# A block's twelve TensorE operand addresses, worked out together at its head

## The edit

The ring positions of a block are multiplied out to bytes once, the rings are seen as bytes, and all twelve operands of a block (four one-hots, four high and four low row parts) are described ahead of the products. `pe.lower_ap` has the registers of an operand's address computed at that place in the program, `pe.compute_val` those of a wait's value. The one-hots' and high parts' addresses stand ahead of the wait on `onehot_ready`, the low parts' between it and the wait on `rows_ready`. The eight products, their operands and their order are the same.

```diff
--- before.py
+++ after.py
@@ -12,6 +12,7 @@
 BF16 = mybir.dt.bfloat16
 I32 = mybir.dt.int32
 F16 = mybir.dt.float16
+U8 = mybir.dt.uint8
 
 P = 128
 PARTS = 3
@@ -128,6 +129,9 @@
         resid = sb("resid", [P, NT, D])
         gath = sb("gath", [P, RING, PARTS * D + 2], BF16)
         onehot = sb("onehot", [P, RING, P], BF16)
+        ROW_BYTES, HOT_BYTES = (PARTS * D + 2) * 2, P * 2
+        gath_bytes = gath[:].rearrange("p r d -> p (r d)").bitcast(U8)
+        onehot_bytes = onehot[:].rearrange("p r n -> p (r n)").bitcast(U8)
 
         dst_f = sb("dst_f", [P, PADDED])
         idx_ring = sb("idx_ring", [P, 2, HALF_TILES], I32)
@@ -942,17 +946,29 @@
                     mm(agg_lo[:, 0:1], zeros[:], ones_bf[:, 0:1], start=True, **free)
 
                 def block_products(b, last_block=False):
-                    base = pe.snap((b % RING_BLOCKS) * GROUP)
-                    pair = pe.snap(((b + w) % RING_BLOCKS) * GROUP)
-                    pe.wait_ge(onehot_ready, b + w + pe_base[layer][0])
-                    pe.wait_ge(rows_ready, b + pe_base[layer][1])
+                    base = pe.snap((b % RING_BLOCKS) * (GROUP * ROW_BYTES))
+                    pair = pe.snap(((b + w) % RING_BLOCKS) * (GROUP * HOT_BYTES))
+                    hots_at, rows_at = b + w + pe_base[layer][0], b + pe_base[layer][1]
+                    hots = [onehot_bytes[:, bass.ds(pair + j * HOT_BYTES, HOT_BYTES)].bitcast(BF16)
+                            for j in range(GROUP)]
+                    high = [gath_bytes[:, bass.ds(base + j * ROW_BYTES, 4 * D)].bitcast(BF16) for j in range(GROUP)]
+                    lows = [gath_bytes[:, bass.ds(base + (j * ROW_BYTES + 4 * D), 2 * lo_cols)].bitcast(BF16)
+                            for j in range(GROUP)]
+                    for at in (hots_at, rows_at):
+                        pe.compute_val(at)
                     for j in range(GROUP):
-                        oh = onehot[:, bass.ds(pair, GROUP), :][:, j:j + 1, :]
-                        tile_rows = gath[:, bass.ds(base, GROUP), :][:, j:j + 1, :]
+                        pe.lower_ap(onehot_bytes[:, bass.ds(pair + (j * HOT_BYTES + HOT_BYTES - 2), 2)].bitcast(BF16))
+                    for operand in high:
+                        pe.lower_ap(operand)
+                    pe.wait_ge(onehot_ready, hots_at)
+                    for operand in lows:
+                        pe.lower_ap(operand)
+                    pe.wait_ge(rows_ready, rows_at)
+                    low = agg[p][:, 0:D] if layer else agg_lo[:, 0:lo_cols]
+                    for j in range(GROUP):
                         flags = ends if last_block and j == GROUP - 1 else free
-                        mm(agg[p][:, 0:2 * D], oh, tile_rows[:, :, 0:2 * D], start=False, **flags)
-                        low = agg[p][:, 0:D] if layer else agg_lo[:, 0:lo_cols]
-                        last = mm(low, oh, tile_rows[:, :, 2 * D:2 * D + lo_cols], start=False, **flags)
+                        mm(agg[p][:, 0:2 * D], hots[j], high[j], start=False, **flags)
+                        last = mm(low, hots[j], lows[j], start=False, **flags)
                     return last
                 for k, (begin, end) in enumerate(sub_spans(pe, first, shared, parts)):
                     if 0 < k <= len(between):
```

## The computation

```python
def _sage_layer(x, src, dst, inv_deg, W_self, W_neigh, b):
    agg = jax.ops.segment_sum(x[src], dst, num_segments=N_NODES)
    mean = agg * inv_deg[:, None]
    return x @ W_self + mean @ W_neigh + b
h = relu(_sage_layer(layernorm(x), ...)); h = relu(_sage_layer(h, ...)); h = _sage_layer(h, ...)
x = x + h
x = x + ffn(layernorm(x))   # the half of the nodes with the highest router weight: w2(gelu(w1(x))) * weight
```

## The kernel as it stood

| | |
|---|---|
| time, median of 3 runs | 5509.95 us (5494.56 to 5515.96) |
| span of the profiled execution | 6674.4 us |
| PE busy, PE weight load busy | 4538.9 us (68%), 2870.7 us (43%) |
| POOL busy | 3592.2 us (54%) |
| DVE busy, ACT busy | 2474.3 us (37%), 1087.1 us (16%) |
| DMA | 1057.15 MB, mean 158 GB/s |

### One profiled run, no edit

One profiled execution on the slowest core, in us unless ns is written; L12 is line 12 of the kernel. 1 busy time (PEld: TensorE's weight loads), 2 busy tenths in 40 slices (PEclk: granted clock), 3 DMA queues, 4 the chain that ended last, 5 costly groups with the idle time before them and its releaser, 6 DMA issues.

```text
span 6674.4 us, 106521 instructions
## 1 busy us (share of the span) xinstructions
PE 4538.9 (68%) x21019; PEld 2870.7 (43%) x21020; DVE 2474.3 (37%) x6444; ACT 1087.1 (16%) x2645; POOL 3592.2 (54%) x3790
## 2 busy tenths in 40 slices
PE   0465566657897775567776656664788988778884
PEld 0122223225775442244552222321566765556664
DVE  7244444443333332112222223332333344444446
ACT  6000111111112120000000000110111232223331
POOL 0544454435554665666666666656666555655551
PEclk9667777778998887788897777776889998899997
DMA  9334444445665554566665555554555654444445
GB/s 305 111 112 122 127 136 138 118 116 179 206 216 151 152 151 142 164 188 192 202 196 147 145 151 153 154 143 141 175 183 187 195 153 128 139 130 137 132 133 185
DMA packets 569508, 1057.15 MB, mean 158 GB/s; under 512 B 145479, under 2 KB 377875, under 8 KB 559827
## 3 DMA queue, kind: packets, MB, share of 16 engines
q0 software_dynamic: 241920, 743.42, 39.1%
q10 hardware_dynamic: 213078, 267.53, 11.7%
q1 hardware_dynamic: 114429, 45.18, 2.6%
HBM read 907.18 MB, written 148.63 MB: 158 GB/s over the span
## 4 chain that ended last, share of the span: by engine, by line
PE 31%; issue 28%; another core or an unknown queue 11%; DVEq 10%; DVE 9%; POOL 4%; ACT 3%; DMA 2%; ACTq 1%; SPq 0%; POOLq 0%
PE agg L953 10%; POOL gath L726 4%; PE y L1043 3%; PE agg L955 3%; PE hid L1033 2%; PE y L785 2%; PE lo L955 2%; PE hid L889 2%; PE lo L889 2%; PE count_ps L889 2%; DVEq L1315 2%; DVEq L1335 2%; DVEq L1450 1%; DVE onehot L1315 1%
## 5 line engine op out<-in xcount | busy, mean ns | idle before, releaser
L726 POOL DMA_INDIRECT gath<-table,idx_ring x3780 | 3590.7, 950 | 2947.8 <-issue 1280.6
L953 PE MATMUL agg<-gath,onehot 128*128 x4896 | 2055.3, 448 | 1173.0 <-issue 865.0
L953 PEld LDWEIGHTS agg<-gath,onehot 128*128 x4896 | 531.3, 109 | 1961.8 <-issue 1663.0
L955 PE MATMUL agg<-gath,onehot 128*128 x3264 | 993.6, 304 | 134.9 <-issue 129.0
L1315 DVE TENSOR_TENSOR onehot<-count_ps,dst_f 128x512 f32 x607 | 419.7, 691 | 1500.9 <-remote 706.0
L1322 DVE TENSOR_SCALAR onehot<-iota_row,window_base,dst_f 128x128 f16 x1324 | 342.4, 331 | 981.6 <-remote 344.2
L955 PE MATMUL lo<-gath,onehot 128*128 x1632 | 536.9, 329 | 36.8 <-issue 34.9
L1043 PE MATMUL y<-w_sb,hidT 128*128 128x256 f32 x1568 | 406.5, 417 | 115.0 <-ACT hidT L1947 92.8
L955 PEld LDWEIGHTS agg<-gath,onehot 128*128 x3264 | 343.2, 105 | 326.8 <-issue 240.6
L1033 PE MATMUL hid<-featT,w_gnn 128*128 128x128 f32 x3136 | 400.3, 285 | 58.1 <-issue 57.5
L1033 PEld LDWEIGHTS hid<-featT,w_gnn 128*128 128x128 f32 x3136 | 383.4, 200 | 80.1 <-issue 71.6
(11 more groups left out here) (204 smaller groups left out, 4412.0 us busy)
## 6 DMA issues: line engine op xcount, KB each, us to landing
dense<-counts_dram ACTq DMA_DIRECT2D x75, 1024.0 KB
gath<-table,idx_ring POOLq DMA_INDIRECT x3780
table<-split ACTq DMA_DIRECT2D x194, 192.0 KB
dense<-rows_f ACTq DMA_DIRECT2D x72, 512.0 KB
counts_dram<-dense ACTq DMA_DIRECT2D x16, 1600.0 KB, 8.4
rows_f<-y ACTq DMA_DIRECT2D x194, 128.0 KB
table<-gath ACTq DMA_DIRECT2D x24, 768.0 KB, 8.4
xb<-x ACTq DMA_DIRECT2D x97, 128.0 KB
```

The costliest lines, as they stand in the source:

```text
L726: g.indirect_dma_start(gath[:, j, 0:PARTS * D], None, table[layer][:, :], bass.IndirectOffsetOnAxis(ap=idx_ring[:, h, i:i + 1], axis=0)).t ...
L953: mm(agg[p][:, 0:2 * D], oh, tile_rows[:, :, 0:2 * D], start=False, **flags)
L955: last = mm(low, oh, tile_rows[:, :, 2 * D:2 * D + lo_cols], start=False, **flags)
```

## Forecast, written ahead of the run

It took TensorE's issue and GpSimd's gather to bound the kernel in turn. About 75 us gained from inner gaps, less 35 us for more address operations, left 40 us off 5510 us: 5470 us, range 5360 to 5600.

## On the chip

New time over old: 0.9976, so close to no change.

The changed kernel takes 5494.1 us (median of 20 runs), the kernel before 5507.5 us (20 runs): a ratio of 0.9976, 95% interval 0.9967 to 0.9984. It is faster by 13 us, 0.24%.

A forecast was written before the change was run, and what follows sets the result against it.

The forecast's parts named there:

- the gaps inside a block: Between a block's products on TensorE: about 310 us of idle gaps, 180 us on the path, half gained, about 75 us unprofiled.
- The 145 us for the first products: Gaps before the first products of tiles two to four: somewhat less than the second products' 164 us, about 145 us.
- The share of the path: TensorE's work and issue were given 59% of the chain, which left 180 us of about 310 us of inner gaps.
- the gather's pace of 5.0 us a block: On GpSimd: a four-tile block's gathers cost about 5.0 us, more than its products take.
- The number of operations: Address operations on TensorE: twelve a block against nine, three more at 74 ns, 270 us in all, 35 us exposed.
- The strongest way to the other side: At block heads: twelve operations uncovered, 0.9 us each block, 1100 us in all, a tenth on the path, giving 5620 us.
- the address work would run while a block waits: At block heads: address work put ahead of the two waits runs while one-hots or rows are missing; no separate size given.
- A change within 0.5%: Outcome for the whole kernel's time: chance 0.20, beside 0.54 for faster and 0.26 for slower by over 0.5%.

## Review

### Why the prediction was wrong

**What the change gains, and where.** The main cause of the 13 us is a shorter step from the end of a wait to a block's first product, and it counts in the first layer only. In the kernel before, two address operations (143 and 60 ns by the median) came between the wait for the rows and the first product; in the changed kernel they are done before the wait. In layer 0 the median time from the word that the rows had landed to the product's start fell from 0.35 to 0.05 us, and from the word on the one-hots from 0.46 to 0.15 us. The layer's last low product came 15 to 22 us earlier in the three traces with the new block in it or with its first addresses early. With all address work bundled but put behind the waits the kernel took 5504.8 us, 0.9996 of the kernel before (0.9985 to 1.0006), so bundled work gains nothing when it stands there. With only the first tile's addresses ahead and the rest between the products again it took 5484.5 us, 0.9970 (0.9958 to 0.9982), so the early first addresses are enough for the whole gain. The Trainium skill, "Perfetto Trace Analysis", section "Sequencer Loop", says that engine instructions are pushed to a queue and wait there, while control instructions are executed by the sequencer itself. By that rule register work costs only where it finds the queue empty. The trace agrees: the tiles are 0.33 us apart with and without the seven operations between the products (51 to 79 ns each), and the two behind the wait delay the first product.

**Layers 1 and 2 gain nothing.** GpSimd starts a gather every 1.25 us, and 2520 of them make 3150 us of the 3309 us that the two layers take. In layer 0 its 1260 gathers make 1575 us of the 1908 us between the first and the last product, and they wait 343 us for products to free their slots, so a shorter step of TensorE counts there. With the change in layer 0 alone the kernel took 5491.3 us (0.9975 of the kernel before, 0.9965 to 0.9984), with it in layers 1 and 2 alone 5505.2 us (1.0001, 0.9992 to 1.0010). Leaving the low part's product out of those two layers, 964 us of TensorE's busy time, brought only 34 us. The Trainium skill's "Perfetto Trace Analysis", section "GPSIMD Engine Instruction", advises to time such instructions by the spacing of their starts rather than by the reported duration. Here the two are 1.25 and 0.95 us, and the 65% busy that the profile has for GpSimd hides that it is the pacemaker.

**The step that failed: the gaps inside a block.** The prediction took about 310 us of gaps between a block's products, from rows of an execution that was some 1170 us slower than the timed ones, put 180 us of them on the path and let half be gained, 75 us after scaling. In an execution of the normal length the second products' issue gaps are 26 us, not 164 us, and a block's products are already packed. The term that was to bring the gain had nothing to take. A slower execution was scaled down by one factor (5510/6674), but it was not slower by one factor: register operations that take at most 0.17 us took up to 1.4 us in it, 643 of 11016 took over 0.2 us, 442 us in all, and in the block that was read two gaps lie over operations of 0.7 us. The 145 us for the first products was misread besides: in that block their gaps are the larger ones, 1.02 and 0.34 us against 0.81 and 0.17 us.

**The share of the path.** The prediction used the 59% that TensorE and issue had in the slow execution's chain (31% and 28%) for all blocks alike. It had named the gather's pace of 5.0 us a block, yet did not take layers 1 and 2 out of the sum. In the normal execution GpSimd's gathers have 20% of the chain and DMAs 11%.

**The number of operations.** It took the twelve named addresses for twelve operations, three more than the nine before, and charged 35 us. They were fused into three (111, 55 and 55 ns), six fewer. This error went against the gain and was the smaller one. The strongest way to the other side, twelve operations in a row at each block's head for 5620 us, fell with it: even with all bundled work behind the waits the kernel was no slower than before (5504.8 us, 0.9996).

**What was right.** That the address work would run while a block waits. But that was the smaller part of the argument and had no price of its own. The step is 0.3 us shorter, and in layer 0 such waits are 114 in the kernel before, which gives 34 us as an estimate, of which 15 to 22 us show at that layer's end and 13 us in the time. The direction came right with it, but the prediction drew it from gaps that were not there, less a cost that was not there either: to that extent it was luck. A change within 0.5% had a chance of only 0.20.

**Open.** Why 15 to 22 us at the end of layer 0 are 13 us at the end of the kernel. In the traces, layers 1 and 2 are 5 to 14 us longer after an early end of layer 0, with the old block in them too, and each such figure comes from a single trace. With the bundled work behind the waits, layer 0 still ended 5 us earlier (2067.0 against 2072.4 us) at the same total time, which no run explains. No run kept the old, longer operations between the products and moved the first two alone; that those seven cost nothing is read from the kernel before's timeline.

### What to carry to other kernels

Look for address work right behind a wait, where nothing runs over it, and put the first operands' addresses ahead of the wait. The ones between the products can stay where the timeline shows the products packed, as here. Before pricing gaps, see whether the profiled span fits the timed runs; where it did not, the small gaps were six times too large (164 us against 26 us). And where two loops pace different stages, split the saving by stage before multiplying by a share of the chain.

### What the runs showed of the hardware

- One fused register operation of TensorE's sequencer did the work for four addresses in about the time of one: 55 ns for the four low parts in the changed kernel, against 51 ns for one in the kernel before.
- The 6674.4 us execution of the kernel before had register operations of up to 1411 ns, where the 5495.6 us one had none over 170 ns; the mean granted TensorE clock was 0.828 against 0.888.
- Without the 964 us of products in layers 1 and 2 the mean granted clock was 0.854 in the trace, against 0.888 with them.
- Between the event that ended a wait and the product's start lay 0.05 us when the weight load held the wait, and 0.35 us when an address operation held it and another followed (medians, layer 0, waits for the rows).
